# A new order of the projections among sixteen attention steps, with two of ScalarE's copies exchanged

### What does this kernel compute?

```python
def attn(x, Q, K, V, O):                        # 16 heads of 64; no scaling
    q, k, v = (einsum('nhm,btm->bnth', W, x) for W in (Q, K, V))
    scores = where(causal, einsum('bnqh,bnkh->bnqk', q, k), -1e10)
    z = einsum('bnqk,bnkh->bnqh', softmax(scores), v)
    return einsum('ma,bqa->bqm', O, z.transpose(0, 2, 1, 3).reshape(4, 256, 1024))
x = layernorm(x + attn(x, Q, K, V, O))
x = layernorm(x + cross_attention(q=x, k=v=ctx, Wq, bq, Wk, bk, Wv, bv, Wo, bo, mask))   # rotary q and k, 16 heads of 8
x = layernorm(x + x + experts(rmsnorm(x)))       # top 2 of 8 experts
```

### What was edited?

The lists of items by step are written anew. The q and k projections now stand in pairs (`y4, y5` in step 1, `y6, y7` in step 9, four of the next batch in steps 13 and 14), v in pairs in steps 2 and 10, the output projection is split into `o0` and `o1` in steps 5 and 6, the two query products share one bank in one item `q` in step 12, and steps 3, 8 and 15 have no item. The v projections of a batch's first half move from the end of the batch before into its own step 2. ScalarE copies z at the start of a step, ahead of the probabilities. The last batch has a list of its own, its interleaved row units start at step 13, and normalising moves from step 8 to step 10. `psT` stays one bank.

```diff
@@ -326,16 +326,17 @@
 
 
 
-        STEP_ITEMS = {0: ["y2"], 1: ["ctx"], 2: ["y3"], 3: ["k0", "k1"], 4: ["y4", "v1"], 5: ["o"], 6: ["y5", "v3"],
-                      7: ["cv"], 8: ["y6"], 9: ["xt"], 10: ["y7"], 11: ["q0", "q1"], 12: ["next-v0"],
-                      13: ["next-v2"], 14: ["next-y0"], 15: ["next-y1"]}
-        ITEMS = [n for t in range(H) for n in STEP_ITEMS[t]]
-        BEFORE = ["next-y0", "next-v0", "next-v2", "next-y1"]
-        OF_LAST = ["o", "xt", "q0", "q1"]
-        STEP_FIRST = {t: [n for n in names if n not in OF_LAST] for t, names in STEP_ITEMS.items()}
-        for t, name in ((0, "s-xw"), (1, "s-rows"), (5, "s-o0"), (9, "s-o1"), (11, "s-mask0"), (12, "s-mask1")):
+        STEP_ITEMS = {0: ["ctx"], 1: ["y4", "y5"], 2: ["v0", "v2"], 4: ["k0", "k1"], 5: ["o0"], 6: ["o1"], 7: ["cv"],
+                      9: ["y6", "y7"], 10: ["v1", "v3"], 11: ["xt"], 12: ["q"], 13: ["next-y0", "next-y1"],
+                      14: ["next-y2", "next-y3"]}
+        STEP_LAST = {**STEP_ITEMS, 13: [], 14: []}
+        OF_LAST = ["o0", "o1", "xt", "q"]
+        BEFORE = ["next-y0", "next-y1", "next-y2", "next-y3"]
+        STEP_FIRST = {t: [n for n in STEP_ITEMS.get(t, []) if n not in OF_LAST] for t in range(H)}
+        for t, name in ((0, "s-rows"), (2, "s-xw"), (5, "s-o0"), (6, "s-o1"), (11, "s-mask0"), (12, "s-mask1")):
             STEP_FIRST[t].append(name)
-        FIRST_ALL = BEFORE + [n for t in range(H) for n in STEP_FIRST[t]]
+        in_order = lambda steps: [n for t in range(H) for n in steps.get(t, ())]
+        ITEMS, ITEMS_LAST, FIRST_ALL = in_order(STEP_ITEMS), in_order(STEP_LAST), BEFORE + in_order(STEP_FIRST)
         NI, NI_FIRST = len(ITEMS), len(FIRST_ALL)
         assert NI_FIRST % 2 == 0 and NI % 2 == 0
         by = lambda n: "act" if n.replace("next-", "")[0] == "v" or n in ("ctx", "xt", "s-rows", "s-o0") else "dve"
@@ -349,11 +350,13 @@
                 self.b, self.first, self.last = b, first, last
 
             def items(self, t):
-                names = (STEP_FIRST if self.first else STEP_ITEMS).get(t, ())
-                return [n for n in names if not (self.last and n.startswith("next-"))]
+                return (STEP_FIRST if self.first else STEP_LAST if self.last else STEP_ITEMS).get(t, ())
+
+            def names(self):
+                return FIRST_ALL if self.first else ITEMS_LAST if self.last else ITEMS
 
             def at(self, name):
-                return FIRST_ALL.index(name, len(BEFORE)) if self.first else ITEMS.index(name)
+                return FIRST_ALL.index(name, len(BEFORE)) if self.first else self.names().index(name)
 
             def bank(self, name):
                 return ps[self.at(name) % 2]
@@ -366,7 +369,7 @@
                 return 0 if self.first else self.b * COUNT[eng] + (COUNT_FIRST[eng] - COUNT[eng])
 
             def emptied_at(self, n):
-                names = FIRST_ALL if self.first else ITEMS
+                names = self.names()
                 eng = by(names[n])
                 return eng, self.base(eng) + sum(by(m) == eng for m in names[:n + 1])
 
@@ -378,12 +381,13 @@
             n = pl.at(name) - 2
             if n >= 0:
                 eng, v = pl.emptied_at(n)
+                pe.wait_ge(proj_act if eng == "act" else proj_dve, v)
             else:
 
-                eng, v = "dve", pl.base("dve") + n + 1
-            pe.wait_ge(proj_act if eng == "act" else proj_dve, v)
-
-        ROW_STEP = 12
+                pe.wait_ge(proj_act, pl.base("act"))
+                pe.wait_ge(proj_dve, pl.base("dve"))
+
+        ROW_STEP = 13
 
         def slot(h):
 
@@ -481,7 +485,7 @@
                                             rinv[:, s, 0:1].broadcast_to((P, P)), ALU.mult)
                     nc.gpsimd.tensor_tensor(prob[:, s, P:3 * P], prob[:, s, P:3 * P],
                                             rinv[:, s, 1:2].broadcast_to((P, S)), ALU.mult).then_inc(prob_ready, 1)
-                    if h == 6 and not pl.first:
+                    if h == 8 and not pl.first:
 
                         ch = Steps(pool, pool_chain, b - 1, 1)
                         wait_alone(pool, passed, var_ready, b)
@@ -547,12 +551,12 @@
 
             def step(pl, plan, t):
                 b = pl.b
+                if t % 4 == 0 and (t >= 8 or not pl.first):
+                    take_z(b, t - 8)
                 if t - 3 < H and (t >= 3 or not pl.first):
                     take_prob_T(b, t - 3)
                 if t < H:
                     exps(b, t)
-                if t % 4 == 0 and (t >= 8 or not pl.first):
-                    take_z(b, t - 8)
                 for name in pl.items(t):
                     if by(name) != "act":
                         continue
@@ -574,9 +578,6 @@
                     else:
                         v_copy(int(name[-1]), pl.made(name), pl.bank(name))
 
-            v_copy(0, 2, ps[1])
-            v_copy(2, 3, ps[0])
-
             def program(plan):
                 for t in range(H):
                     step(Place(0, True, False), plan, t)
@@ -640,12 +641,9 @@
                 if name[0] == "y":
                     y_proj(b, int(name[1]), bank)
                 elif name[0] == "v":
+                    if name == "v0":
+                        pe.wait_ge(xb_ready, b + 1)
                     v_proj(int(name[1]), bank)
-                elif name == "next-v0":
-                    pe.wait_ge(xb_ready, b + 2)
-                    v_proj(0, bank)
-                elif name == "next-v2":
-                    v_proj(2, bank)
                 elif name.startswith("next-y"):
                     y_proj(b + 1, int(name[-1]), bank)
                 elif name == "ctx":
@@ -683,11 +681,11 @@
                         last = nc.tensor.matmul(bank[:, c * P:(c + 1) * P], ctx_T[:, c * P:(c + 1) * P],
                                                 xw_T[:, 2, :], start=True, stop=True)
                     last.then_inc(proj_ready, 1)
-                elif name == "o":
-
-                    pe.wait_ge(z_copied, b * (H // 4))
-                    out_proj(nc, bank, z_T, o_T, 0)
-                    out_proj(nc, bank, z_T, o_T, 1).then_inc(proj_ready, 1)
+                elif name in ("o0", "o1"):
+                    if name == "o0":
+
+                        pe.wait_ge(z_copied, b * (H // 4))
+                    out_proj(nc, bank, z_T, o_T, int(name[1])).then_inc(proj_ready, 1)
                 elif name == "xt":
                     pe.wait_ge(x1_ready, b)
                     for q in range(QT):
@@ -695,17 +693,18 @@
                     last.then_inc(proj_ready, 1)
                 else:
                     pe.wait_ge(proj_act, pl.emptied("xt"))
-                    w = xw_T[:, 0, :] if name == "q0" else xws_T[:, 0, :]
-                    nc.tensor.matmul(bank[:, 0:S], w, x1_T[:, :], start=True, stop=True).then_inc(proj_ready, 1)
+                    for n, w in enumerate((xw_T[:, 0, :], xws_T[:, 0, :])):
+                        last = nc.tensor.matmul(bank[:, n * S:(n + 1) * S], w, x1_T[:, :], start=True, stop=True)
+                    last.then_inc(proj_ready, 1)
 
             def score_four(pl, h):
 
                 b = pl.b
 
-                if h >= 4:
+                if h >= 8:
                     pe.wait_ge(proj_dve, pl.emptied(f"y{h // 2 + 1}"))
                 elif pl.first:
-                    pe.wait_ge(proj_dve, 2)
+                    pe.wait_ge(proj_dve, h // 2 + 2)
                 else:
                     pe.wait_ge(proj_dve, pl.base("dve"))
                 pe.wait_ge(masked, b * H + h + 4)
@@ -731,7 +730,7 @@
 
                 b = pl.b
                 if h == 0:
-                    pe.wait_ge(proj_act, 2 if pl.first else pl.base("act"))
+                    pe.wait_ge(proj_act, pl.emptied("v2"))
                 if h == 8:
                     pe.wait_ge(proj_act, pl.emptied("v3"))
                 v = lambda n, t: v_n[:, t, (n % H) * DH:(n % H + 1) * DH]
@@ -760,7 +759,7 @@
                     for rb, i in row_units(plan, t):
                         if rb == 0 and i == 0:
 
-                            pe.wait_ge(proj_dve, pl.emptied("q1"))
+                            pe.wait_ge(proj_dve, pl.emptied("q"))
                             pe.wait_ge(ops_loaded, 16 * (OPS_FIXED + (B - 1) * OPS_K + (B - 2) * OPS_Q))
                         pe.wait_ge(row_max, rb * plan.rows + i + 1)
                         row_scores_unit(nc, pe, g, plan, rb, i, row_scores)
@@ -768,12 +767,11 @@
                     pv_four(pl, t - 7)
 
             y_proj(0, 0, ps[0])
-            pe.wait_ge(xb_ready, 1)
-            v_proj(0, ps[1])
+            y_proj(0, 1, ps[1])
             pe.wait_ge(proj_dve, 1)
-            v_proj(2, ps[0])
-            pe.wait_ge(proj_act, 1)
-            y_proj(0, 1, ps[1])
+            y_proj(0, 2, ps[0])
+            pe.wait_ge(proj_dve, 2)
+            y_proj(0, 3, ps[1])
 
             def program(plan):
                 for t in range(H):
@@ -897,23 +895,23 @@
```

(42 more changed lines are left out.)

### What did one profiled run look like?

The page is one execution under the profiler, slowest core; times in us unless marked ns, Lnnn a source line. Parts: engine busy times, 40 slices in busy tenths (PEclk is TensorE's granted clock), DMA queues, the critical chain, the costliest instruction groups (busy, mean ns, idle before and its releaser), DMA issues. The chain is left out here.

```text
span 325.3 us, 7132 instructions
## 1 busy us (share of the span) xinstructions
PE 275.1 (85%) x2200; PEld 203.2 (62%) x2200; DVE 173.9 (53%) x728; ACT 160.7 (49%) x456; POOL 88.8 (27%) x196
## 2 busy tenths in 40 slices
PE   0978998898888979889799486999895999999990
PEld 0846675686666856668677375575554376776680
DVE  0646564636847367473688318375565263334256
ACT  1225778745677566674766103536455553333410
POOL 0004344424434244342534030104324100000003
PEclk9997999999999999999999979999999799999997
DMA  7900100011040100301012000750000000000002
GB/s 225 310 0 20 37 6 0 10 28 25 1 100 8 30 18 24 73 0 42 9 35 67 8 3 14 197 154 6 1 0 6 2 3 0 0 0 0 0 2 64
DMA packets 23357, 12.43 MB, mean 38 GB/s; under 512 B 7346, under 2 KB 23061, under 8 KB 23317
## 3 DMA queue, kind: packets, MB, share of 16 engines
q1 hardware_dynamic: 22066, 11.38, 13.1%
q10 hardware_dynamic: 1254, 0.60, 0.6%
HBM read 10.18 MB, written 1.70 MB: 37 GB/s over the span
## 5 line engine op out<-in xcount | busy, mean ns | idle before, releaser
L480 POOL TENSOR_TENSOR prob<-prob,rinv 128x128 f32<-128x128 f32 x64 | 25.6, 400 | 110.1 <-DVE rinv L842 110.1
L540 ACT ACTIVATE prob_T<-px 128x384 f32<-128x384 f32 x64 | 31.1, 485 | 47.1 <-PE px L726 47.1
L726 PE MATMUL px<-ident,prob 128*128 128x128 f32 x192 | 32.9, 280 | 10.8 <-ACT prob_T L540 10.7
L726 PEld LDWEIGHTS px<-ident,prob 128*128 128x128 f32 x192 | 20.8, 141 | 30.2 <-issue 24.4
L482 POOL TENSOR_TENSOR prob<-prob,rinv 128x256 f32<-128x256 f32 x64 | 39.2, 612 | 0.0
L1185 DVE SCALAR_TENSOR_TENSOR k_op<-pd,comb,k_op 128x128 f32<-128x128 f32 x64 | 18.0, 344 | 32.1 <-PE pd L1097 32.1
L624 PE MATMUL ps<-x_T,big 128*128 128x256 f32 (+1 forms) x128 | 33.2, 382 | 2.3 <-ACT ctx_T L561 1.4
L826 DVE COPY y_T<-ps 128x512 f32<-128x512 f32 x32 | 22.0, 688 | 19.7 <-PE ps L624 19.7
L533 ACT ACTIVATE prob<-prob,nmax 128x256 f32<-128x256 f32 x64 | 31.9, 499 | 0.0
L1097 PEld LDWEIGHTS pd<-k_op 128*128 128x128 f32 x256 | 29.8, 192 | 3.4 <-issue 3.3
L531 ACT ACTIVATE prob<-prob,nmax 128x128 f32<-128x128 f32 x64 | 25.7, 401 | 12.3 <-DVE nmax L837 11.6
(11 more groups left out here) (213 smaller groups left out, 543.7 us busy)
## 6 DMA issues: line engine op xcount, KB each, us to landing
q_op<-q_parts_d SPq DMA_DIRECT2D x12, 192.0 KB
big<-in_L_ffn_w SPq DMA_DIRECT2D x4, 512.0 KB, 7.5
k_op<-k_parts_d SPq DMA_DIRECT2D x36, 32.0 KB
q_parts_d<-q_parts SPq DMA_DIRECT2D x4, 192.0 KB, 1.9
y_T<-in_L_attn_Q SPq DMA_DIRECT2D x2, 256.0 KB, 4.1
z_T<-in_L_attn_K ACTq DMA_DIRECT2D x2, 256.0 KB, 4.8
x_n<-in_x SPq DMA_DIRECT2D x2, 256.0 KB, 6.1
big<-in_L_attn_V SPq DMA_DIRECT2D x1, 512.0 KB, 7.2
```

The source lines that it names most:

```text
L480: nc.gpsimd.tensor_tensor(prob[:, s, 0:P], prob[:, s, 0:P], rinv[:, s, 0:1].broadcast_to((P, P)), ALU.mult)
L540: nc.scalar.activation(prob_T[:, slot(h), :], psT[:, 0:3 * P], ACT.Copy).then_inc(prob_T_copied, 1)
L726: last = nc.tensor.transpose(psT[:, c * P:(c + 1) * P], prob[:, h % 4, c * P:(c + 1) * P], ident[:, :])
```

### How long did it take before?

| | |
|---|---|
| time, median of 3 runs | 326.89 us (326.58 to 329.56) |
| profiled execution: its own time, its span | 327.11 us, 325.3 us |
| mean granted clock of TensorE | 0.977 of full speed |
| busy over the span: PE, PEld, DVE, ACT, POOL | 275.1, 203.2, 173.9, 160.7, 88.8 us |
| PE busy from 24 to 52 us, 52 to 84, 84 to 116 | 24.11, 28.71, 28.80 us |
| PE busy from 116 to 150 us, 150 to 165 | 30.37, 13.09 us |

### What was predicted before the run?

The prediction took TensorE to bound the self-attention stage. About 10 of 13.0 us of waits would go and 2 us come back, a net 8 us: 326.9 - 8 = 319 us, with a range of 313.5 to 325.0.

### What happened to the run time?

The edit cost 1.4% of the run time.

The changed kernel took 332.4 us (330.61 to 335.45, 4 runs) beside 327.23 us (326.58 to 329.56, 4 runs) for the kernel before: a ratio of 1.0142 (95% interval 1.0095 to 1.0188), 1.4% slower. The profiled execution is the shortest of the four: 330.61 us, span 328.8 us, 3.5 us more than the span before, at a mean granted clock of 0.968; the other three ran at 0.947 to 0.963. Matmuls kept TensorE busy for 274.0 us, so its work did not grow.

The account below looks back on a forecast made before the run.

Parts of the forecast that it names:

- So only TensorE's own idle time can go: Self-attention stage, 24 to 165 us: TensorE is busy some nine tenths, its work stays the same, so only its idle time can shrink.
- The gain: TensorE's waits for ScalarE in self-attention: with a transpose and about two projections' worth nearly each step, about 10 of 13.0 us go.
- The z copy falls under the score products.: ScalarE's z copy at the start of a step: it runs while TensorE makes score products; no separate size given.
- The slower way that the prediction named: ScalarE becomes the chain: z copies hold up 16 transposes, adding 7.8 us, about 334.7 us; slower by over 1% with 0.07.
- What would come back: Steps with two v copies: ScalarE lags into the z copy and next transpose, 0.5 us in each of four batches, 2 us.
- the 0.485 us of the sum: Steps with two v copies: time taken for each copy in ScalarE's least work, 1.39 + 2 x 0.485 = 2.36 us.
- the 1.39 us of the sum: ScalarE's least time a step for the probabilities' copy and two exponentials: 0.485 + 0.499 + 0.401 = 1.39 us.

### Why was the prediction wrong?

It forecast 319 us, 8 us less; the kernel became 5.2 us slower. The main cause is a part that the prediction did not price. The change moved the query products from step 11 to step 12 (with normalising and the transposes that they need), and the last batch's row units from step 12 to 13. With all of this moved back in the new layout, the kernel took 325.0 us instead of 332.4. With this part alone put into the old kernel, it took 336.4 instead of 327.3 us, where up to 3.9 us are waits for the late normalising, which the changed kernel has not.

- **The step that failed: "So only TensorE's own idle time can go", read as if waits could only shrink.** The prediction looked at TensorE and ScalarE, left out VectorE's order and put new waits for VectorE at nothing. In the attention stage TensorE's waits that name VectorE grew from 4.5 to 10.2 us. At step 11 the seven operations on the queries, 3 us, fall under the products that end one group of four heads and the scores that begin the next, when there is nothing to mask. At step 12 they stand between the masks of heads 12 and 13, whose scores are ready. Exponentials, the copies of the next batch's q and k projections, and row maxima all queue behind: ScalarE stood 2.63 us, the second pair of next-batch projections 1.90 us in each loop batch, the second row unit 2.15 us. With the queries moved back but the row units still at step 13, the kernel took 328.2 us: 4.2 us for the queries' place, and 3.1 us more for the row units that begin a step later and come three a step.
- **The gain: nearly each step would have two projections' worth of products, so about 10 of 13.0 us of waits would go.** Only 4.7 us went: the wait of 2.3 us for the cv product's bank, and 2.4 us of the transposes' 10.7. Length of a step was the wrong measure here; room between one transpose and the next is the right one. Score products stand ahead of their step's transpose, so they lengthen step 8 without parting its transpose from that of step 9: the two stand 1.22 us apart, and the second waits 0.67 us. With one projection moved into step 8 and one into step 12 (the queries at step 11), the waits behind these two steps vanished in the loop's batches and the time fell from 325.0 to 322.3 us. With the keys moved out of step 4 into step 3 it rose to 328.3 us, for the same reason and a wait in step 3.
- **"The z copy falls under the score products."** Right: in the changed kernel ScalarE copied z at 163.78 us in 0.60 us and then still stood 1.38 us until the next transpose was made. With ScalarE's old order the changed kernel took 336.9 us, 4.5 us more. The slower way that the prediction named, z holding up the probabilities, is therefore not what happened.
- **What would come back: ScalarE lags in the steps with two v copies, 2 us in four batches.** Of the right size, but in another place: not the transposes but products that need the bank of a v copy waited, 0.92 us once and 0.46 us four times, 2.8 us in all. A v copy took 0.58 us, not the 0.485 us of the sum. The least time of ScalarE's three instructions is a little lower than the 1.39 us of the sum, since they overlap: two copies of probabilities stand 1.27 us apart at 165.76 and 167.03 us, with both exponentials between.
- **The balance itself** gained little. Steps 0 to 11 of a loop batch went from 30.4 to 28.0 us, but 0.9 us of that are the query products that left them, and with ScalarE's old order they took 29.3 us: some 1.4 us are the exchange of the copies and 0.2 us the order of the items. With queries and row units back at their old steps the new layout, with z ahead of the probabilities, is 0.7% faster than the old kernel; without the exchange that form was not run, nor was the exchange in the old layout. The first batch became 1.5 us longer and the start as much shorter. How much of the former is the order no run settled: before, the batch's clock was partly at the half level (0.66 granted from 28 to 32 us), after it was not (1.00).

How much of the 4.2 us is the wait itself and how much a lower clock behind it (below) no run parted. Two executions at the same mean granted clock of 0.963 took 332.45 us (changed) and 331.05 us (queries moved back alone), and two at 0.968 took 330.61 us (changed) and 327.62 us (row units moved back too). By these few executions, an estimate: 1.4 of the 4.2 us and 3.0 of the 7.4 us are there at an equal clock, and the rest went with the clock.

### What carries over to other kernels?

When items are moved to even out one engine, write down for every engine in what order its instructions then stand: here a chain of seven small operations, 3 us, was free where its engine would wait anyway, and between two results that others were waiting for it held TensorE up for 1.90 to 2.15 us a batch, with a lower clock behind. When one edit does two things, time each alone: here the exchange of two copies gave most of what the new order seemed to give in steps 0 to 11. Where one buffer couples two engines, even out the room between its uses, not the length of a loop's steps.

### What did the runs show of the hardware?

The same wait cost two different times. In the changed kernel TensorE stood 1.90 us at the second pair of next-batch projections in both loop batches, yet steps 12 to 15 took 12.59 us in one and 10.96 us in the other. The profile by stretches, just behind the two waits (us, busy time of PE, PEld, DVE, ACT and POOL with counts, granted clock, DMA):

```profile
91.50:94.80 3.30, 3.25 (x13) 2.41 (x13) 2.48 (x8) 1.71 (x7) 1.43 (x3) 0.69 0.26 87
131.50:134.50 3.00, 2.40 (x13) 1.97 (x15) 2.83 (x9) 2.30 (x10) 1.94 (x4) 1.00 0.24 84
```

After the first wait the granted clock was 0.69 on average, most of the stretch at 1.2 GHz; after the second it stayed at 2.4 GHz. So a stall has a second price of up to 1.6 us here, and not each time. With ScalarE's old order put back it was the other way round: 10.96 us in the first of the two batches and 12.65 us in the second. The Trainium skill, "TensorE: Matmul & The Clock Gate", section "Part 1: The HAM clock gate", states that the clock gate has only a half and a full level; this trace agrees, with 0.50 granted from 93 to 95 us and 1.00 up to 92.5 us, and with the transpose behind each of the two waits:

```profile
93.98 0.85 PE L725 MATMUL px<-ident,prob 128*128 128x128 f32 x3
...
133.94 0.49 PE L725 MATMUL px<-ident,prob 128*128 128x128 f32 x3
```

The last batch's stretch from step 12 to its last `pv_four` was granted 0.92, 0.92 and 0.84 in the three kernels with the queries at step 12 (20.55, 20.16 and 21.18 us), in each of which TensorE stood 2.15 us at the second row unit; in the five with the queries at step 11, the kernel before among them, it was granted 1.00 (17.18 us with the row units from step 13, 15.37 us in the other four).
